# Third convolution's sums moved from TensorE to VectorE, two dummies fewer, and a reordered head

### What does this kernel compute?

```python
# x: (4, 64, 64, 128) float32
c1 = conv3x3(elu(x), W1) + b1            # 128 -> 128 channels
c2 = conv3x3(c1, W2) + b2                # 128 -> 256 channels
a, b = split(c2, 2); c3 = a * sigmoid(b)
q, k, v = c3@Wq+bq, c3@Wk+bk, c3@Wv+bv   # 4, 4 and 16 columns, 4096 tokens
atten = causal_softmax(q k^T / 4) @ v
t = x + c3 + tile(atten, 8) @ W3 + b3
z = layernorm(t); t = t + (z z^T) z
# then an expert layer on layernorm(t): per expert top 8 tokens, pooled,
# gelu(pooled @ weight1) @ weight2, scattered back to the tokens
```

### Which lines change?

Three constants change. Four instead of six warming matmuls precede the first convolution. The sum half of `c1` of group 2 is joined by VectorE (`add_m` and `pixels` there) and no longer by TensorE. In `HEAD`, `w2_own` of half 1 and its low part stand behind the forms, the high and the low part of x group 1 and behind the first copy of sums, and `w2_own_low` stands behind `w2_forms`.

```diff
-WARM_START, WARM_Z, WARM_LIN, WARM, WARM_OUT = 6, 17, 7, 12, 5
+WARM_START, WARM_Z, WARM_LIN, WARM, WARM_OUT = 4, 17, 7, 12, 5
...
-SUMS_BY_PE = (("c1", 0), ("c1", 1), ("c1", 2))
-SUMS_BY_DVE = (("c2b", 0), ("c2a", 0))
+SUMS_BY_PE = (("c1", 0), ("c1", 1))
+SUMS_BY_DVE = (("c1", 2), ("c2b", 0), ("c2a", 0))
...
-    ("w1_sums",), ("exp_x", 1), ("w1_low",), ("low_x", 0), ("elu", 1), ("w2_own", 1), ("forms_x", 1),
-    ("high_x", 1), ("w2_own_low", 1), ("low_x", 1), ("small",),
-    ("negated",), ("copy_m", "c1", 0), ("exp_x", 2), ("w2_forms", 1), ("elu", 2), ("forms_x", 2), ("pixels", "c1", 0),
+    ("w1_sums",), ("exp_x", 1), ("w1_low",), ("low_x", 0), ("elu", 1), ("forms_x", 1), ("high_x", 1),
+    ("low_x", 1), ("negated",), ("small",), ("copy_m", "c1", 0), ("w2_own", 1), ("w2_forms", 1), ("w2_own_low", 1),
+    ("exp_x", 2), ("elu", 2), ("forms_x", 2), ("pixels", "c1", 0),
...
-    ("w2_forms", 0), ("elu", 3), ("low_c", 1), ("w2_sums", 0), ("w2_own_low", 0), ("masks",), ("pixels", "c1", 2),
+    ("w2_forms", 0), ("elu", 3), ("low_c", 1), ("w2_sums", 0), ("w2_own_low", 0), ("masks",), ("add_m", "c1", 2), ("pixels", "c1", 2),
```

### What did one profiled run look like?

One profiled execution on the slowest core, in us unless ns is written; L12 is line 12 of the kernel. 1 busy time (PEld: TensorE's weight loads), 2 busy tenths in 40 slices (PEclk: granted clock), 3 DMA queues, 4 the chain that ended last, 5 costly groups with the idle time before them and its releaser, 6 DMA issues. The chain is left out here.

```text
span 356.4 us, 6365 instructions; the slowest of 8 cores (355.2 to 356.4 us)
## 1 busy us (share of the span) xinstructions
PE 330.9 (93%) x2366; PEld 242.2 (68%) x2366; DVE 249.7 (70%) x587; ACT 184.2 (52%) x325; POOL 99.7 (28%) x120
## 2 busy tenths in 40 slices
PE   2999999999999999999999999999999868988994
PEld 1689998999988888878666655555544865664232
DVE  5999969888797777689588699798221598671033
ACT  5667654627255356355455656665798159440001
POOL 6000236688773622412204011102010167000000
PEclk9999999999999999999999999999999999989998
DMA  8711013000000000010010079169200499379603
GB/s 190 223 39 38 2 38 94 0 2 1 2 2 30 2 29 2 1 31 1 0 31 0 2 259 301 62 234 300 86 3 0 155 318 337 90 297 300 199 2 118
DMA packets 8030, 34.02 MB, mean 95 GB/s; under 512 B 1344, under 2 KB 1984, under 8 KB 4800
## 3 DMA queue, kind: packets, MB, share of 16 engines
q1 hardware_dynamic: 8000, 33.62, 29.3%
HBM read 32.57 MB, written 1.05 MB: 94 GB/s over the span
## 5 line engine op out<-in xcount | busy, mean ns | idle before, releaser
L1561 DVE TENSOR_REDUCE mpart<-ps 128x1 f32<-128x512 f32 (+2 forms) x144 | 87.1, 639 | 21.0 <-PE ps L870 18.6
L1280 ACT ACTIVATE ex<-ps 128x512 f32<-128x512 f32 (+1 forms) x136 | 74.1, 586 | 53.5 <-PE ps L892 42.8
L790 PE MATMUL ps<-cp,w2s 128*128 128x256 f32 (+1 forms) x576 | 89.5, 291 | 0.7 <-DVE cp L1529 0.6
L790 PEld LDWEIGHTS ps<-cp,w2s 128*128 128x128 f32 x576 | 78.6, 189 | 12.2 <-issue 7.8
L870 PE MATMUL ps<-kst,qst 128*128 128x512 f32 (+2 forms) x144 | 55.3, 403 | 0.4 <-DVE qm L1584 0.2
L892 PE MATMUL ps<-qm,kst 128*128 128x512 f32 (+2 forms) x144 | 51.9, 394 | 0.8 <-DVE qm L1584 0.3
L922 PE MATMUL ps<-ex,vs 128*17 128x512 f32 (+2 forms) x288 | 38.2, 562 | 0.2 <-ACT ex L1280 0.2
L870 PEld LDWEIGHTS ps<-kst,qst 128*128 128x128 f32 x144 | 26.5, 189 | 14.2 <-ACT ex L1280 5.3
L790 PE MATMUL ps<-xp,w1s 128*128 128x256 f32 (+1 forms) x252 | 34.7, 288 | 0.0
L892 PEld LDWEIGHTS ps<-qm,kst 128*128 128x128 f32 x144 | 25.9, 188 | 12.6 <-ACT ex L1280 6.9
L790 PEld LDWEIGHTS ps<-xp,w1s 128*128 128x128 f32 x252 | 32.1, 189 | 1.4 <-issue 1.0
(11 more groups left out here) (215 smaller groups left out, 550.1 us busy)
## 6 DMA issues: line engine op xcount, KB each, us to landing
wa<-in_f SPq DMA_DIRECT2D x11, 1024.0 KB, 11.1
late<-in_f SPq DMA_DIRECT2D x6, 1024.0 KB, 12.7
xn<-in_x_nat SPq DMA_DIRECT2D x8, 256.0 KB, 2.7
zt<-in_f SPq DMA_DIRECT2D x2, 1024.0 KB, 5.8
T<-in_f SPq DMA_DIRECT2D x2, 1024.0 KB, 6.1
z<-in_f SPq DMA_DIRECT2D x2, 1024.0 KB, 8.1
xi<-in_x_cm SPq DMA_DIRECT2D x6, 320.0 KB, 3.8
T<-in_w SPq DMA_DIRECT2D x1, 1152.0 KB, 11.4
```

Of the source, the lines that this page charges most:

```text
L790: mm = pe.matmul(acc[:, a, dst, :], w[:, wi, dy, form, lo:lo + C], x[:, xi_, src, form, :], start=(m == wi == xi_ == 0), stop=(m >= HALF - ...
L1280: act.activation(ex[:, n % ESL, 0:w], ring(("exp", g, u))[:, 0:w], ACT.Exp).then_inc(e_out.sem, 1)
L1561: dve.tensor_reduce(mpart[:, g % 2, r, c:c + 1], ring(st)[:, 0:w], AX.X, ALU.max).then_inc(smax.sem, 1)
```

### What were the times without the change?

| | before |
|---|---|
| median of 2 runs | 359.03 us |
| profiled execution | 358.42 us |
| its span on the slowest core (core 5) | 356.4 us |
| spans of the 8 cores | 355.2 to 356.4 us |
| PE busy | 330.9 us, 93% |
| DVE busy | 249.7 us, 70% |
| ACT busy | 184.2 us, 52% |
| POOL busy | 99.7 us, 28% |

### Faster or slower?

The kernel now needs 0.66% more time.

The changed kernel was slower by 0.66%: the ratio to the kernel before is 1.0066, with a 95% interval of 1.0045 to 1.0087. With 359.9 us before (median of 27 runs), that is 2.4 us more (1.6 to 3.1), about 362.3 us. The profiled execution took 362.48 us, with spans of 357.3 to 360.5 us on the eight cores. (The plain median of 28 runs, 366.98 us, holds runs disturbed by a lower clock and isn't compared.)

The account below looks back on a forecast made before the run. It took VectorE's chain up to the low part of x group 3 to bound the head: 1.0 + 1.65 = 2.65 us later, so 359.0 + 2.6 = 361.6 us, 8 times in 10 between 359.4 and 363.2.

Parts of the forecast that it names:

- VectorE and TensorE meet at the fourth convolution: Head: x group 3's low part leaves VectorE at 40.3 us; TensorE starts the fourth convolution at 40.45, without a wait.
- The sums add 1.65 us to VectorE: Ahead of x group 3's low part: two additions of 0.42 us and a 0.88 us pixel pass, some 1.65 us.
- The reordering leaves VectorE idle and puts 1.0 us of W2's work behind: VectorE idles between 15.24 and 16.62 us, waiting for x group 1's high part; 1.0 us of W2 work follows.
- The copy of group 1's sums comes 1 us later and eats TensorE's saving: Copy TensorE already awaits 0.27 us comes about 1 us later, eating most of the roughly 1.5 us matmul saving.
- Two dummies fewer give at most 0.2 us at the first convolution: Start of the first convolution on TensorE: removing two warming matmuls gains at most 0.2 us.
- The sum: VectorE's low part of x group 3 comes 1.0 + 1.65 = 2.65 us later, about 43 us; TensorE waits.
- The delay stays to the end: After the head VectorE has idle time and TensorE none, so the delay lasts: 359.0 + 2.6 = 361.6 us.
- The rival (357.3 us): Head: VectorE's chain is less tight; TensorE keeps 1.5 us plus 0.2 us, giving 357.3 us; no separate chance given.
- The danger of a lower clock: TensorE, idle before its first convolution and in new gaps, runs at the lower clock for a while; no size given.

### Why the prediction held

The prediction was +2.6 us (361.6 us, range 359.4 to 363.2). Measured were +2.4 us, 0.66% of 359.9 (0.45 to 0.87%). The main cause is the one that it named: in the head VectorE sets the pace. Its stretch, the time from the end of the low part of x group 0 to the end of that of x group 3, which the fourth convolution waits for, grew from 28.11 to 30.00 us in the median core. The sums moved onto it make 1.6 us of that: with them alone back on TensorE the stretch was 28.43 us and the kernel took 1.0009 of the time before (0.9996 to 1.0023).

- **VectorE and TensorE meet at the fourth convolution.** Right. In the trace after, the low part ends at 42.57 us and TensorE starts at 42.63, after a wait of 1.15 us.
- **The sums add 1.65 us to VectorE.** Right: 1.57 us by putting them back in the changed kernel, 1.60 by having them without the reordering.
- **The reordering leaves VectorE idle and puts 1.0 us of W2's work behind.** Right: VectorE waits 1.34 us for the high part of x group 1 in its place, and the stretch grows by 0.90 us (28.43 with four dummies and the reordering, 27.53 with four dummies alone). In time the changed kernel with the old order took 1.0039 of the time before (1.0020 to 1.0058), against 1.0066 (1.0045 to 1.0087); the intervals overlap, so this term is shown by the traces and not by the time.
- **The copy of group 1's sums comes 1 us later and eats TensorE's saving.** Right in kind: the wait grew from 0.27 to 1.28 us on core 5. Two waits that it didn't name came as well: 0.99 us for the low part of c group 1 and 0.36 us for W2's low part. They didn't count on top, since TensorE still had 1.15 us to wait for x group 3 behind them.
- **Two dummies fewer give at most 0.2 us at the first convolution.** This term was mis-sized. The rows were those of one core, on which the dummies ended as the data came. On the cores where W1 arrived 6.9 to 7.3 us in, the six dummies ran until 14.3 to 14.7 us, and TensorE set the pace from there, with no wait up to the fourth convolution. In the median core the first convolution came 0.7 us earlier in the changed kernel (13.21 against 13.90). With four dummies alone VectorE's stretch fell from 28.11 to 27.53 us, and on one core with W1 at the same time the fourth convolution came 1.0 us earlier. In time that is 0.9988 (0.9966 to 1.0011), not clear of noise.
- **The sum.** The additions were taken from core 5, where the fourth convolution could start at 40.45 us; the median core's was 41.07. Core 5 was the core on which it started earliest. So the additions (0.90 and 1.60) bring 2.5 us over the kernel with four dummies alone, but 1.9 to 2.0 us over the median core before: 41.07 became 43.04, as the dummies gave 0.6 us of the stretch back. The measured 2.4 us is the slowest core's, with an interval of 1.6 to 3.1 us, which holds both. That 2.6 lies within 0.2 us of it is therefore in part luck.
- **The delay stays to the end.** Right: from the first `qkv` to the end the median core needs 309.9 us before and 310.1 after.
- **The rival (357.3 us), that VectorE's chain is less tight than read and TensorE keeps its saving.** It fell. With 1.6 us of work taken off VectorE again, the fourth convolution came 1.65 us earlier (41.39 against 43.04), though TensorE had its 1.5 us of matmuls back.
- **The danger of a lower clock.** It didn't come: with waits up to 1.4 us the granted clock was 1.00 on all eight cores throughout the head of the changed kernel. It lies near: with the two additions on GpSimd TensorE waited 1.9 us at one place, and on four of the eight cores the clock then fell to 0.50.

TensorE did save its 1.5 us of matmuls and the dummies, but what it saved was all spent on waiting for VectorE. With six dummies put back into the changed kernel VectorE's stretch was 30.02 us, the same.

### What carries over to other kernels?

Before moving work from the busiest engine to one that is less busy over the whole span, look at the stage itself: in the first 45 us of the kernel before VectorE was busy 39.5 us and TensorE 37.8 us (core 5), although the page says 70% against 93%. Where two engines meet at one start, price both chains up to that start, and take the base from all cores and not from the slowest one alone. A reordering can open a gap that the old order had filled: here VectorE stood idle 1.34 us. And a move to a third engine can be paid for by the engine that was to be spared: here GpSimd took 0.8 us of additions off VectorE and cost it 0.95 us.

### What did the runs show of the hardware?

GpSimd slowed VectorE where both read SBUF. With the third convolution's two additions on GpSimd, VectorE's two-input tensor_tensor (128x384 f32) took 1.09 and 0.98 us beside them and 0.56 us without. The changed kernel has the same thing in its normal course, beside GpSimd's gate multiplication. Core 3 of it, VectorE and GpSimd, twice the same VectorE instruction:

```profile
53.27 0.81 DVE L449 TENSOR_TENSOR zt<-T 128x640 f32<-128x640 f32 x1
...
62.78 1.76 POOL L1892 TENSOR_TENSOR c<-p 128x512 f32<-128x512 f32 x1 [0.93 <-DVE p L1516]
63.46 1.76 DVE L449 TENSOR_TENSOR zt<-T 128x640 f32<-128x640 f32 x1
```

The Trainium skill, page "SBUF — State Buffer", section "SBUF: two separate sides", describes a port pair shared by the two engines: whichever of a VectorE instruction with two SBUF inputs and a GpSimd instruction that reads SBUF starts first holds it for its whole length. The traces agree in kind: the VectorE instructions above read two SBUF operands each, and beside GpSimd they took about twice their time.

An idle TensorE can cost more than the gap. When VectorE did the low part of x group 3 ahead of the forms of c group 2, TensorE waited 3.70 us before the first `qkv`. A microsecond after that wait its granted clock was down at 0.50 (1.2 GHz), and 72 matmuls took 10.25 us instead of 8.87. With the additions on GpSimd a wait of 1.91 to 1.96 us stood on every core: on four of them the clock fell to 0.50 and 60 matmuls took 8.9 us, on the other four it stayed at 1.00 and they took 7.3 us. So waits of equal length went either way. The waits of up to 1.4 us in the changed kernel left it at 1.00 on all cores.
